# A shared expert moved from the sorted half of a mixture-of-experts kernel into the token-ordered half

## The edit

The shared expert's matmuls, activations and products leave the sorted half. They are done in the first half, one group (512 tokens) at a time, two and three steps after the group's second layer norm. The weighted, transposed row `xfT` (with its split `xf_hi`, `xf_lo`) is made there, and the router reads it. A row sent to the sorted list is now 258 words long (133 before): the normalized row, the residual with the shared expert's result added, the score and the token. The second half adds the routed result to that stored sum, so its per-tile scalars and GpSimd's rebuilding of the residual go. The activation tables are switched to `silu` and back in each step that has a shared expert. The weights are split during steps 2 to 8 of the first half. Loops are unrolled, the ring of rows has 8 groups, and the ring of loaded pairs 8. Cut to its core:

```diff
+    BASE, SCORE, TOKEN = H, 2 * H, 2 * H + 1
...
+        b_n1T, b_cv, b_sc, b_pa, b_lg, b_gate, b_up, b_zd = banks
...
         @block.gpsimd
+            def residual_and_z(g):
+
+                at, h = GROUP * (g % ROW_RING), g % 2
+                if g == 0:
+                    pool.wait_ge(s_tanh, 1)
+                mine = rows[:, at:at + GROUP, BASE:BASE + H]
+                pool.wait_ge(s_z, g + 1)
+                pool.tensor_scalar(mine, rows[:, at:at + GROUP, 0:H], tanh_g[:, 1:2], None, ALU.mult).then_inc(s_gz, 1)
+                pool.wait_ge(s_gz, g + 1)
+                pool.tensor_tensor(mine, mine, x1[:, h, :, :], ALU.add).then_inc(s_base0, 1)
...
         @block.scalar
+            def copy_xf(g):
+                h = g % 2
+                act.wait_ge(s_zT_ps, g + 1)
+                if g >= 2:
+                    act.wait_ge(s_gus, CHUNKS * (g - 1))
+                    act.wait_ge(s_lg, g - 1)
+                act.activation(xf_hi[:, h, :], b_zd[:, :], ACT.Identity, bias=lnb[:, :], scale=lnw[:, :])
+                act.activation(xfT[:, h, :], b_zd[:, :], ACT.Identity, bias=lnb[:, :], scale=lnw[:, :]).then_inc(s_xfT, 1)
+
...
+            def shared_silu(g, m):
+                k = CHUNKS * g + m
+                act.wait_ge(s_gate, k + 1)
+                if g >= 1:
+                    act.wait_ge(s_hs, k - 1)
+                act.activation(act_s[:, m, :], b_gate[:, :], ACT.Silu).then_inc(s_as, 1)
+
+            def weights_hi(e):
+                act.activation(gate_up_hi[:, e], gate_up[:, e], ACT.Copy).then_inc(s_gu_hi, 1)
+
+            for c in range(LAST):
+                if live(c - 4):
+                    copy_xf(c - 4)
+                if live(c - 1):
+                    copy_n1(c - 1)
+                    copy_context(c - 1)
+                if live(c - 5):
+                    act.preload_act_table_set("silu_and_others")
+                    shared_silu(c - 5, 0)
+                    shared_silu(c - 5, 1)
+                    act.preload_act_table_set("natural_log_exp_and_others")
+                if live(c - 2):
+                    copy_probs(c - 2)
+                lo, hi = (0 if live(c) else 1), (2 if live(c - 3) else 1)
                 if lo < hi:
+                    first_roots(c, lo, hi)
...
+                if live(c - 3):
+                    z_norm(c - 3)
+                if live(c - 1):
+                    softmax_exp(c - 1)
+                    copy_values(c - 1)
+                if chosen(c) is not None:
+                    score_exp(chosen(c) // 2)
+                if c == 2:
+                    act.wait_ge(s_sh_in, 16 * 3)
+                    weights_hi(E)
+                    act.activation(down[:, E], down[:, E], ACT.Copy, scale=tanh_g[:, 1:2]).then_inc(s_down_sh, 1)
+                if c == 4:
+                    act.wait_ge(s_big, 16 * 3)
+                if 4 <= c < 4 + E // 2:
+                    weights_hi(2 * (c - 4))
+                    weights_hi(2 * (c - 4) + 1)
+                if c == 4 + E // 2:
+                    act.activation(down[:, 0:E], down[:, 0:E], ACT.Copy, scale=tanh_g[:, 1:2]).then_inc(s_down, 1)
...
         @block.vector
+            def xf_rest(g):
+                h = g % 2
+                dve.wait_ge(s_xfT, g + 1)
+                if g >= 2:
+                    dve.wait_ge(s_gus, CHUNKS * (g - 1))
+                dve.tensor_tensor(xf_lo[:, h, :], xfT[:, h, :], xf_hi[:, h, :].bitcast(F32),
+                                  ALU.subtract).then_inc(s_xf_lo, 1)
+
+            def shared_hidden(g, m):
+                k = CHUNKS * g + m
+                dve.wait_ge(s_as, k + 1)
+                dve.wait_ge(s_gus, k + 1)
+                if g >= 2:
+                    dve.wait_ge(s_dn, g - 1)
+                dve.tensor_tensor(hid_s[:, g % 2, m, :], b_up[:, :], act_s[:, m, :], ALU.mult).then_inc(s_hs, 1)
+
+            def base(g):
+                at = GROUP * (g % ROW_RING)
+                mine = rows[:, at:at + GROUP, BASE:BASE + H]
+                dve.wait_ge(s_dn, g + 1)
+                dve.wait_ge(s_base0, g + 1)
+                dve.tensor_tensor(mine, b_zd[:, :].rearrange("p (j h) -> p j h", h=H), mine, ALU.add).then_inc(s_base, 1)
 
...
+            def weights_lo(e):
+                dve.wait_ge(s_gu_hi, 1 if e == E else e + 2)
+                dve.tensor_tensor(gate_up_lo[:, e], gate_up[:, e], gate_up_hi[:, e].bitcast(F32),
+                                  ALU.subtract).then_inc(s_gu_lo, 1)
...
+            def result(n):
+                slot, tiles = n % PAIR_RING, tiles_of(n)
+                dve.wait_ge(t_dn, n + 1)
+                if n >= RES_RING:
+                    dve.wait_ge(stored[(n - RES_RING) % PAIR_RING], 32 * ((n - RES_RING) // PAIR_RING + 1))
+                dve.tensor_tensor(res[:, n % RES_RING, 0:tiles], b_dn2[:, 0:tiles * H].rearrange("p (i h) -> p i h", i=tiles),
+                                  srow[:, slot, 0:tiles, BASE:BASE + H], ALU.add).then_inc(t_res, 1)
+
...
         @block.tensor
+            def shared_gate_up(g, m):
+                h, k = g % 2, CHUNKS * g + m
+                if k == 0:
+                    pe.wait_ge(s_gu_lo, 1)
+                pe.wait_ge(s_xf_lo, g + 1)
+                if k >= 1:
+                    pe.wait_ge(s_hs, k)
+                for bank, at, signal in ((b_gate, m * P, s_gate), (b_up, I + m * P, s_gus)):
+                    for i, (xf, w) in enumerate(((xf_hi, gate_up_lo), (xf_hi, gate_up_hi), (xf_lo, gate_up_hi))):
+                        last = pe.matmul(bank[:, :], w[:, E, at:at + P], xf[:, h, :], start=(i == 0), stop=(i == 2))
+                    last.then_inc(signal, 1)
+
+            def shared_down(g):
+                if g == 0:
+                    pe.wait_ge(s_down_sh, 1)
+                pe.wait_ge(s_hs, CHUNKS * (g + 1))
+                pe.wait_ge(s_xfT, min(g + 3, GROUPS))
+                if g >= 1:
+                    pe.wait_ge(s_base, g)
+                for j in range(GROUP):
+                    for m in range(CHUNKS):
+                        last = pe.matmul(b_zd[:, j * H:(j + 1) * H], hid_s[:, g % 2, m, j * P:(j + 1) * P], down[:, E, m, :],
+                                         start=(m == 0), stop=(m == CHUNKS - 1))
+                last.then_inc(s_dn, 1)
+
+            for c in range(LAST):
+                pair = placed_pair(c)
+                if live(c - 4):
+                    z_transposes(c - 4)
+                if live(c - 1):
+                    transposes(c - 1)
+                if live(c - 5):
+                    shared_gate_up(c - 5, 0)
+                if pair is not None:
+                    ranks(pair // 2)
+                if live(c - 5):
+                    shared_gate_up(c - 5, 1)
+                if live(c - 2):
+                    probs_transposes(c - 2)
+                if live(c - 6):
+                    shared_down(c - 6)
+                if live(c - 1):
+                    scores(c - 1)
+                if live(c - 4):
+                    logits(c - 4)
+                if live(c - 2):
+                    attend(c - 2)
+                if live(c - 1):
+                    values(c - 1)
 
...
-                for bank in range(2):
-                    for m in range(CHUNKS):
-                        at = slice(bank * I + m * P, bank * I + (m + 1) * P)
-                        for k, (xf, w) in enumerate(((xf_hi, gate_up_lo), (xf_lo, gate_up_hi), (xf_hi, gate_up_hi))):
-                            last = pe.matmul(gus_v[bank][:, m, cols], w[:, E, at], xf[:, h, cols],
-                                             start=(k == 0), stop=(k == 2))
-                last.then_inc(s_gus, 1)
-
...
-                    for m in range(CHUNKS):
-                        pe.matmul(acc, hid_s[:, h, m, i * P:(i + 1) * P], down[:, E, m, :], start=(m == 0), stop=False)
...
+            for c in range(TILE_PAIRS + 3):
+                if live2(c):
+                    z_transpose(c)
+                if live2(c - 1):
+                    if 2 * (c - 1) % BODY == 0:
+                        words[2 * (c - 1) // BODY] = experts_of_body(2 * (c - 1) // BODY)
+                    gate_and_up(c - 1, of(words, c - 1))
+                if live2(c - 2):
+                    hidden_transposes(c - 2)
+                if live2(c - 3):
+                    down_products(c - 3, of(words, c - 3))
```

More of the change, by code:

```diff
@@ L213, in flamingo_kernel @@
         s_fill = sem("s_fill")
[L214 to L220, removed]
@@ L221, in flamingo_kernel @@
-        stored = [sem(f"stored{i}") for i in range(RING)]
-        b_n1T, b_ctxT, b_sc, b_val, b_pT, b_att, b_zT, b_lg = banks
+        r_in = [sem(f"r_in{i}") for i in range(PAIR_RING)]
+        t_zT_ps, t_xfT, t_xf_lo = sem("t_zT_ps"), sem("t_xfT"), sem("t_xf_lo")
+        t_gu, t_act, t_hid = sem("t_gu"), sem("t_act"), sem("t_hid")
+        t_hT_ps, t_hT, t_dn, t_res = sem("t_hT_ps"), sem("t_hT"), sem("t_dn"), sem("t_res")
+        stored = [sem(f"stored{i}") for i in range(PAIR_RING)]
```

(215 more changed lines are left out.)

718 lines of the change are left out of this document (233 added, 485 removed).

## The program it belongs to

```python
x = x + tanh(g_xattn[0]) * xattn(layernorm(x), ctx, ctx, W_out, b_out)   # one head, softmax over 120 rows
x = x + tanh(g_ffn[0]) * ffn(layernorm(x), ...)

def ffn(hidden_states, ...):
    xf = layernorm_wb(hidden_states)                   # 8192 x 128, weights ln_w and ln_b
    logits = xf @ router_w                             # 8 experts
    top_idx, top_score = argmax(logits), sigmoid(max(logits))
    xe = xf * top_score                                # for the chosen expert alone
    routed = (silu(xe @ gate_w[e]) * (xe @ up_w[e])) @ down_w[e]      # 128 -> 256 -> 128
    shared = (silu(xf @ sh_gate) * (xf @ sh_up)) @ sh_down
    return hidden_states + routed + shared
```

## Baseline

| what | value |
|---|---|
| median of 3 runs | 367.17 us (364.46 to 370.21) |
| span of the profiled execution | 365.4 us |
| TensorE (PE) busy | 299.0 us, 82% |
| VectorE (DVE) busy | 239.4 us, 66% |
| GpSimd (POOL) busy | 204.8 us, 56% |
| ScalarE (ACT) busy | 199.9 us, 55% |
| second half, first to last TensorE work | from about 158 to 354 us |

### One profiled run, no edit

How to read it: one execution, slowest core, us unless ns; L and a number is a source line. 1 busy time by engine, 2 the same in 40 slices (tenths; PEclk the granted TensorE clock), 3 DMA queues, 4 the chain that set the end, 5 groups by cost and what they waited for, 6 DMA issues and landing times.

```text
span 365.4 us, 9483 instructions
## 1 busy us (share of the span) xinstructions
PE 299.0 (82%) x2299; PEld 278.9 (76%) x2300; DVE 239.4 (66%) x1032; ACT 199.9 (55%) x533; POOL 204.8 (56%) x345
## 2 busy tenths in 40 slices
PE   0498997898898753059999999999999999999960
PEld 0487987787887642039998998999899899999960
DVE  2278887878877355947677667767767766766630
ACT  3479997898888647235354444435435444443500
POOL 3223268888888757622565465556556456555640
PEclk9999999999999865559999999999999999999995
DMA  8994243344331112321121111111111112110000
GB/s 132 221 284 111 58 121 109 87 121 137 85 93 46 48 37 80 85 62 45 47 58 48 41 54 51 44 46 50 50 46 53 44 43 56 51 45 31 30 9 0
DMA packets 36409, 26.11 MB, mean 71 GB/s; under 512 B 4870, under 2 KB 33801, under 8 KB 36384
## 3 DMA queue, kind: packets, MB, share of 16 engines
q1 hardware_dynamic: 31344, 16.99, 19.6%
q0 software_dynamic: 4320, 8.56, 7.5%
q10 hardware_dynamic: 720, 0.27, 0.3%
HBM read 16.64 MB, written 9.62 MB: 72 GB/s over the span
## 4 chain that ended last, share of the span: by engine, by line
PE 56%; issue 14%; POOL 9%; DMA 9%; ACT 5%; DVE 4%; SPq 0%; POOLq 0%; ACTq 0%; DVEq 0%
PE bank L1135 14%; PE bank L1145 14%; PE bank L1169 9%; PE bank L1171 9%; DMA sorted_rows<-rows,pos 7%; POOL sorted_rows L397 5%; PE bank L1157 4%; POOL n L384 4%; PE bank L1114 3%; ACT probs L523 2%; DMA x_sb<-in_x 1%; PE bank L1037 1%; ACT rows L548 1%; DVE x L670 1%; PE bank L1057 1%
## 5 line engine op out<-in xcount | busy, mean ns | idle before, releaser
L439 POOL DMA_INDIRECT out<-res,token x71 | 71.8, 1011 | 82.1 <-issue 67.4
L397 POOL DMA_INDIRECT sorted_rows<-rows,pos x64 | 63.5, 993 | 20.7 <-issue 16.5
L602 ACT ACTIVATE xf_hi<-bank,lnb,lnw 128x256 fp32r<-128x256 f32 (+1 forms) x36 | 20.2, 561 | 73.2 <-PE bank L1114 73.1
L949 DVE TENSOR_TENSOR hid_s<-bank,act_s 128x512 f32<-128x512 f32 (+1 forms) x36 | 24.6, 684 | 38.0 <-ACT act_s L619 38.0
L384 POOL TENSOR_SCALAR n<-x_sb,root,x_bias 128x128 f32<-128x128 f32 x64 | 27.8, 446 | 35.3 <-DVE x_bias L722 34.5
L1169 PE MATMUL bank<-down,hid_s 128*128 128x128 f32 x284 | 43.3, 275 | 0.7 <-DVE hidT_r L935 0.7
L1171 PE MATMUL bank<-down,hidT_r 128*128 x284 | 43.3, 275 | 0.0
L1145 PE MATMUL bank<-xf_lo,gate_up_hi 128*128 128x256 f32 (+1 forms) x144 | 40.8, 283 | 0.0
L1145 PE MATMUL bank<-xf_hi,gate_up_lo 128*128 128x256 f32 (+1 forms) x144 | 40.7, 283 | 0.0
L1145 PE MATMUL bank<-xf_hi,gate_up_hi 128*128 128x256 f32 (+1 forms) x144 | 40.2, 279 | 0.0
L619 ACT ACTIVATE act_s<-bank 128x512 f32<-128x512 f32 (+1 forms) x36 | 21.3, 591 | 34.2 <-PE bank L1145 34.2
(11 more groups left out here) (132 smaller groups left out, 733.1 us busy)
## 6 DMA issues: line engine op xcount, KB each, us to landing
srow<-sorted_rows SPq DMA_DIRECT2D x71, 66.5 KB
x_sb<-in_x SPq DMA_DIRECT2D x16, 256.0 KB, 3.4
ctx_sb<-in_ctx SPq DMA_DIRECT2D x16, 240.0 KB, 4.0
out<-res,token POOLq DMA_INDIRECT x71, 2.3
gate_up<-in_L_ffn_gate_w SPq DMA_DIRECT2D x1, 1024.0 KB, 7.2
gate_up<-in_L_ffn_up_w SPq DMA_DIRECT2D x1, 1024.0 KB, 9.1
sorted_rows<-rows,pos POOLq DMA_INDIRECT x64, 2.8
sorted_rows<-filling SPq DMA_DIRECT2D x5, 66.5 KB, 4.3
```

The costliest lines, as they stand in the source:

```text
L397: pool.indirect_dma_start(out=scratch, out_offset=bass.IndirectOffsetOnAxis(ap=pos[:, (c // 2) % 2, (c % 2) * GROUP + j:(c % 2) * GROUP + ...
L439: pool.indirect_dma_start(out=out_rows, out_offset=bass.IndirectOffsetOnAxis(ap=token[:, slot, i:i + 1], axis=0), in_=res[:, slot, i, :], ...
```

## Timing with the edit

The edit cost 15.2% of the run time.

The kernel became slower: 423.49 us (median of 4 runs, 421.69 to 423.67) against 367.52 us (median of 4). The ratio is 1.152 with a 95% interval from 1.146 to 1.159. The profiled execution of the changed kernel spans 421.9 us, that of the kernel before 365.4 us.

A forecast was written before the change was run, and what follows sets the result against it. It took TensorE as the second half's limit and balanced engines, with ScalarE's added work and waits, as setting the first half's steps: 367 - 76 + 95 - 10 = 376 us, range 353 to 396 us.

The forecast's parts named there:

- twelve longer steps: First half: each full step with a shared expert grows by about 6.2 us, so twelve cost 74 us.
- weight splits: First half: splitting the weights, moved into ScalarE's steps, costs about 6 us.
- the last steps and the middle part: Five last steps cost about 15 us; the middle, TensorE nearly idle, loses weight splits and some late scatters, about 10 us.
- the second half: Sorted half, TensorE the limit: a pair falls from 5.26 to an allowed 3.1 us, saving about 76 us over 36 pairs.
- the growth of a first-half step: First half, engines already balanced at 6.7 us a step: ScalarE's added work and waits lengthen a full step by about 6.2 us.
- a wait of 1.6 us between its two silus: First-half step: ScalarE sits about 1.6 us until VectorE's product and the next matmuls free the shared PSUM banks.
- the cost of the table loads: First-half step: two table loads of 1.28 us each, within ScalarE's added work of about 4.3 us.

## Review

### Why the prediction was wrong

The forecast was 376 us, in a range of 353 to 396; it came out at 423.49 us. The direction was right, the size of the loss was not. Of the 47 us that were missed, 31 lie in the first half, up to ScalarE's copy of group 13 of the 16 (forecast +80 us, 74 for twelve longer steps and 6 for weight splits; measured +111) and 20 in the last steps and the middle part (forecast +5, measured +25.5); the second half came out 4 us better.

**Right: the second half.** The forecast took 2.95 us of TensorE work for a pair, allowed 3.1 us, and counted a saving of 76 us (2.16 us over 36 pairs is 78). A pair took 2.93 us, and the stretch from TensorE's first work on sorted rows to the end went from 207.0 to 127.0 us, a saving of 80 us.

**Wrong: the growth of a first-half step.** It was put at 6.2 us, as ScalarE's added work (4.3 us) plus a wait of 1.6 us between its two silus plus 0.4 us; twelve steps were to cost 74 us, and the weight splits 6 us more. The twelve cost 104.5 us (86.7 to 191.2 us). In the last seven, where no weights are split, a step took 15.5 us instead of the 7.2 us of before, a growth of 8.2 us; in the first five it took 16.6 us. Two things failed in that step of the argument.

First, the wait was seen but put into the wrong queue. Both sets of gate and up matmuls use the same two PSUM banks, so TensorE may not start the second set until VectorE has multiplied the first. TensorE stands still for that time, 54.2 us over the 16 steps or 3.4 us each, and in the step read from 175.2 to 189.9 us TensorE has no other gap: the loop of the first half closes through its queue. ScalarE is on that loop only from the step's transposes to the first silu, and VectorE with all that stands in its queue ahead of the product; the wait lasts until the later of the two is done. That is why taking out both table loads of each step, 2.57 us of ScalarE, brought back 21.6 us over 16 steps and not 41. In the first five of the twelve steps nothing came back (83.4 us against 83.0), for in four of them VectorE, busy with weight splits and sums ahead of the product, held the wait at 4.5 to 5.5 us; in the last seven a step became 2.3 us shorter, 1.6 us of which was TensorE's work at a higher clock.

Second, the forecast priced TensorE's work at the full clock. The wait itself takes the clock away: after 2.8 to 2.9 us of idling the granted clock over the next 5.25 us was 0.67 in one step and 0.50 in the next, by turns, and over the twelve steps it was 0.82 where the kernel before had 0.99. Filling the gap with useless matmuls and leaving everything else as it was held the clock at 1.00 in the last seven steps and brought the kernel from 423.5 to 401.0 us. The Trainium skill, "TensorE: Matmul & The Clock Gate", section "HAM oscillation — how this bites in real kernels", describes a kernel in which a wait in each tile makes each next tile begin at the slower clock; the trace agrees, with the dip once in each of the twelve steps.

The last seven of the twelve steps add up: 10.5 us of TensorE work at the full clock (73.55 us over 7 steps, measured without the wait), 2.1 us for the lower clock (88.24 minus 73.55, over 7) and 2.9 us of wait (20.0 us over 7) make 15.5 us, and 108.22 us over 7 is 15.5: the wait for VectorE's product is all of TensorE's idle time there.

**The main cause of the measured outcome** is that wait of TensorE's second set of shared matmuls for VectorE's first product, with the clock that falls behind it. With that wait alone taken out (the second set overwrites the first, so that half of the shared hidden values is replaced, with all instructions kept) the kernel took 366.3 us, 57.2 us less, which is the whole loss. The twelve steps then took 142.4 instead of 191.2 us. About 22 us of it is the clock, by the run with the filled gap, and about 35 us the standing still and what it delays; this split is approximate, as the two runs leave other waits behind.

**Wrong: the cost of the table loads.** They were counted at 2.57 us a step, all of it paid. In the step from 175.2 to 189.9 us the second load (181.75 to 183.03 us) runs while TensorE's matmuls go on without a gap, and the first is paid only where VectorE is ready for the product before the silu is done. The Trainium skill, "ScalarE: Activation LUTs", section "What ACT_TABLE_LOAD costs", gives 1283 ns for the load and about 1380 ns more for a drain. The load agrees, 1.28 us; of the drain this trace shows nothing: in that step the load starts 0.02 us after the copy before it has ended and the first silu starts 1.29 us after the load's start.

**Wrong: the last steps and the middle part.** The forecast had +15 us for the last steps and -10 us for the middle. From group 13's copy to TensorE's first work on sorted rows it went from 33.3 to 58.8 us. The part that was to shrink did not: TensorE still stands 15.3 us before the first sorted rows (16.9 us before), for a row can be scattered only after the shared expert's result is in it (the scatter of the last group but one waited 4.5 us for that), and the table of tiles follows the last step as it did. The wait between the two sets of matmuls explains the smaller part: with it taken out, the stretch still took 51.3 us.

Without the wait the change is even with the kernel before: 80 us saved in the second half and as much paid ahead of it. Only with the table loads gone as well (the silus replaced by copies) was it faster, 350.5 us. A version that keeps every result and has neither the wait nor the loads was not built.

### What to carry to other kernels

When work is moved into a stage, ask first whether it sends one engine's queue out to another engine and back: matmuls, activation, product, and again matmuls into the same PSUM bank. Such a round trip stands in the in-order queue of the engine that starts it, and its price is the whole path of the others, with all that stands in their queues ahead of the product (table load, copies, weight splits), not the 0.69 us of the product. Where two queues lie on that path, shortening one helps only until the other is the later. And where the engine that waits is TensorE, look for the granted clock behind such waits, for the work there may run at the lower one: here it did in every one of the twelve steps.

### What the runs showed of the hardware

- Idle times of 2.8 to 2.9 us in TensorE were followed in the later steps by a granted clock of 0.67 and 0.50, by turns, over the next 5.25 us; 2.7 us of useless matmuls in the same place kept the clock at 1.00, and the kernel was 22.5 us faster for doing more.
- Such an idle time did not always cost clock: behind a wait of 2.87 us that ended at 263.75 us in the changed kernel the matmuls came every 0.23 us, and with the table loads taken out the clock was 1.00 over the 5.25 us behind a wait of 2.82 us.
- A table load took 1.28 us, and the next activation started 1.29 us after the load's start (177.02 to 178.31 us).
